# A gate half without its join, output additions moved to GpSimd, and all four output squares on ScalarE, in the feed-forward stage of an adaLN block

## What was changed

- Unit (0, 1), gate half, is now added to `acc` by VectorE, between (0, 2) and (0, 3); it was copied to `second` by ScalarE and joined by GpSimd. The up half keeps its copy and its join. The silu waits for VectorE's (0, 3) directly.
- All four squares are done on ScalarE; the mean squares of tiles 2 and 3 by `bn_stats`, `bn_aggr` and a multiply-add on VectorE are gone. The root takes one `tensor_scalar` where it took two.
- The four output additions (`output`) go from VectorE to GpSimd, two each after the product of windows 1 and 2. `o_tmp` has four buffers, and the scaling of tiles 2 and 3 no longer waits for additions.
- In the last step GpSimd adds while VectorE scales.

```diff
@@ buffers
-            second = [sb(f"second{i}", [P, 2, TOK], F32) for i in range(2)]
+            second = [sb(f"second{i}", [P, TOK], F32) for i in range(2)]
-            o_tmp = [sb(f"o_tmp{i}", [P, D], F32) for i in range(2)]
+            o_tmp = [sb(f"o_tmp{i}", [P, D], F32) for i in range(NT)]
             def freed_by_act(unit):
-                return unit[0] == "gu" and unit[3] < 2
+                return unit[0] == "gu" and (unit[3] == 0 or unit[2:] == (1, 1))
@@ GpSimd
-                    join(span, n, j, 0)
-                    join(span, n, j, 1)
+                    join(span, n, j)
                     multiply(n, j)
                     if j == 0 and ending is not None:
-                        root(ending)
+                        root(ending[0])
+                    if j in (1, 2) and ending is not None:
+                        for a in (2 * j - 2, 2 * j - 1):
+                            output(ending[0], ending[1], a)
...
+                def output(t, i, a):
+                    pool.wait_ge(yn_done, NT * t + a + 1)
+                    fence(pool)
+                    pool.tensor_tensor(x1[i][:, a, :], x1[i][:, a, :], o_tmp[a][:], ALU.add).then_inc(o_done, 1)
@@ ScalarE
                 def window(span, n, j, reused, ending=None):
                     evict(span, n, j, 0, 0, reused)
-                    evict(span, n, j, 0, 1, reused)
                     if j:
                         high(n, j - 1, reused)
                     evict(span, n, j, 1, 0, reused)
...
                     evict(span, n, j, 1, 1, reused)
                     if j == 0 and ending is not None:
                         square(ending, 1)
-                    silu(n, j)
+                        square(ending, 2)
+                    silu(span, n, j)
+                    if j == 0 and ending is not None:
+                        square(ending, 3)
@@ VectorE
                     evict(span, n, j, 0, 2)
-                    if ending is not None and j == 1:
-                        for a in range(2, NT):
-                            mean_square(ending[0], a)
+                    evict(span, n, j, 0, 1)
                     if finishing:
                         scaled(ending[0], ending[2], 2)
                     evict(span, n, j, 0, 3)
...
                     evict(span, n, j, 1, 2)
-                    if finishing:
-                        output(ending[0], ending[1], 2)
...
                     evict(span, n, j, 1, 3)
-                    if ending is not None and j == 0:
-                        for a in range(2, NT):
-                            output_statistics(ending[0], a)
-                        for a in range(2, NT):
-                            output_aggregate(ending[0], a)
-                    if finishing:
-                        output(ending[0], ending[1], 3)
...
                     if ending is not None and j == 1:
-                        t, i, b = ending
                         for a in range(2):
-                            scaled(t, b, a)
-                        for a in range(2):
-                            output(t, i, a)
+                            scaled(ending[0], ending[2], a)
```

More of the change, by code:

```diff
@@ L1468, in adaln_block @@
             ss = sb("ss", [P, NT], F32)
-            yst = sb("yst", [P, 2, 6], F32)
-            ymv = sb("ymv", [P, 2, 2], F32)
             ms = sb("ms", [P, NT], F32)
             rrms = sb("rrms", [P, NT], F32)
-            o_tmp = [sb(f"o_tmp{i}", [P, D], F32) for i in range(2)]
+            o_tmp = [sb(f"o_tmp{i}", [P, D], F32) for i in range(NT)]
             bank = [ps(f"bank{i}", [P, TOK], F32) for i in range(BANKS)]
@@ L1489, in adaln_block @@
             ss_done = sem("ss_done")
-            yst_self = sem("yst_self")
-            ymv_self = sem("ymv_self")
-            meansq_done = sem("meansq_done")
             ms_self = sem("ms_self")
@@ L1654, in root @@
                 def root(t):
-                    pool.wait_ge(ss_done, 2 * t + 2)
+                    pool.wait_ge(ss_done, NT * t + NT)
                     fence(pool)
[L1658 to L1662, removed]
+                    pool.tensor_scalar(ms[:], ss[:], 1.0 / D, RMS_EPS, ALU.mult, ALU.add).then_inc(ms_self, 1)
+                    pool.wait_ge(ms_self, t + 1)
                     fence(pool)
@@ L1670, in low, with join @@
                     pool.tensor_tensor(act_part[1][:, j % 3, :], acc[j % 3][:, 1, :], act_part[0][:, j % 3, :].bitcast(F32), ALU.subtract).then_inc(act_lo, 1)
-                def join(span, n, j, w):
-                    pool.wait_ge(act_freed, span.act_freed(("gu", j, w, 1)))
-                    pool.wait_ge(dve_freed, span.dve_freed(("gu", j, w, 3)))
+                def join(span, n, j):
+                    pool.wait_ge(act_freed, span.act_freed(("gu", j, 1, 1)))
+                    pool.wait_ge(dve_freed, span.dve_freed(("gu", j, 1, 3)))
                     fence(pool)
-                    pool.tensor_tensor(acc[j % 3][:, w, :], acc[j % 3][:, w, :], second[j % 2][:, w, :], ALU.add).then_inc(summed, 1)
+                    pool.tensor_tensor(acc[j % 3][:, 1, :], acc[j % 3][:, 1, :], second[j % 2][:], ALU.add).then_inc(summed, 1)
                 def multiply(n, j):
                     pool.wait_ge(silu_done, IC * n + j + 1)
-                    pool.wait_ge(summed, 2 * (IC * n + j) + 2)
+                    pool.wait_ge(summed, IC * n + j + 1)
                     fence(pool)
                     pool.tensor_tensor(acc[j % 3][:, 1, :], acc[j % 3][:, 0, :], acc[j % 3][:, 1, :], ALU.mult).then_inc(mul_done, 1)
+                def output(t, i, a):
+                    pool.wait_ge(yn_done, NT * t + a + 1)
+                    fence(pool)
+                    pool.tensor_tensor(x1[i][:, a, :], x1[i][:, a, :], o_tmp[a][:], ALU.add).then_inc(o_done, 1)
                 def window(span, n, j, ending=None):
@@ L1706, in steady @@
                     for j in range(EARLY_J):
-                        window(span, t + 1, j, ending=t)
+                        window(span, t + 1, j, ending=(t, i))
                 def closing(t, i, b):
@@ L1713, in closing @@
                     root(t)
+                    for a in range(NT):
+                        output(t, i, a)
                 bodies(pool, opening, steady, closing)
@@ L1814, in evict @@
                         if j >= 2:
-                            act.wait_ge(summed, 2 * (IC * n + j - 2) + w + 1)
+                            act.wait_ge(summed, IC * n + j - 1)
                         elif reused:
-                            act.wait_ge(summed, 2 * IC * n)
+                            act.wait_ge(summed, IC * n)
                     fence(act)
                     o = g * OT + w * IC + j
-                    to = acc[j % 3] if g == 0 else second[j % 2]
-                    act.activation(to[:, w, :], span.bank(unit)[:], ACT.Copy, scale=gsc[:, o:o + 1]).then_inc(act_freed, 1)
+                    to = acc[j % 3][:, w, :] if g == 0 else second[j % 2][:]
+                    act.activation(to, span.bank(unit)[:], ACT.Copy, scale=gsc[:, o:o + 1]).then_inc(act_freed, 1)
                 def high(n, j, reused):
@@ L1831, in high, with silu @@
                     act.activation(act_part[0][:, j % 3, :], acc[j % 3][:, 1, :], ACT.Copy).then_inc(act_hi, 1)
-                def silu(n, j):
-                    act.wait_ge(summed, 2 * (IC * n + j) + 1)
+                def silu(span, n, j):
+                    act.wait_ge(dve_freed, span.dve_freed(("gu", j, 0, 3)))
                     fence(act)
@@ L1930, in evict @@
                         dve.wait_ge(act_freed, span.act_freed(("gu", j, w, 0)))
+                    elif (w, g) == (0, 3):
+                        dve.wait_ge(dve_freed, span.dve_freed(("gu", j, 0, 1)))
                     else:
@@ L1936, in evict @@
                     dve.scalar_tensor_tensor(out=a, in0=span.bank(unit)[:], scalar=gsc[:, o:o + 1], in1=a, op0=ALU.mult, op1=ALU.add).then_inc(dve_freed, 1)
[L1938 to L1955, removed]
                 def scaled(t, b, a):
@@ L1959, in scaled @@
                     dve.wait_ge(gb_loaded, (b + 1) * DMA)
-                    if a >= 2:
-                        dve.wait_ge(o_done, NT * t + a - 1)
                     fence(dve)
-                    dve.scalar_tensor_tensor(out=o_tmp[a % 2][:], in0=ps_y[a][:], scalar=rrms[:, a:a + 1], in1=gate_of[GB][:],
+                    dve.scalar_tensor_tensor(out=o_tmp[a][:], in0=ps_y[a][:], scalar=rrms[:, a:a + 1], in1=gate_of[GB][:],
                                              op0=ALU.mult, op1=ALU.mult).then_inc(yn_done, 1)
[L1966 to L1969, removed]
                 def window(span, n, j, following=None, ending=None):
```

## The computation

```python
x = L0_attn_x                                   # (4, 1024, 512) float32
h = layernorm(x) * (1 + ca) + sa
x = x + ga * attn(h, Wq, Wk, Wv, Wo)            # 16 heads, T = 1024
h = layernorm(x) * (1 + cb) + sb
# feed forward, I = 1408, weights FP4 with one scale per group of 128 inputs
gate_up = einsum('bsh,oh->bso', h, w_gu)        # 512 inputs = 4 groups, 2 * 1408 outputs
gate, up = gate_up[..., :I], gate_up[..., I:]
y = einsum('bsi,hi->bsh', silu(gate) * up, w_down)
rms = sqrt(mean(y * y, axis=-1, keepdims=True) + 1e-6)
return x + gb * (y / rms)
```

## Baseline

| What | Value |
|---|---|
| median of 3 runs | 1816.67 us (1811.74 to 1817.64) |
| the profiled execution's own time | 1814.05 us |
| its span in the trace | 1812.3 us |
| TensorE matmul (PE) busy | 1727.4 us, 95% |
| VectorE (DVE) busy | 1203.4 us, 66% |
| ScalarE (ACT) busy | 864.4 us, 48% |
| GpSimd (POOL) busy | 842.9 us, 47% |
| granted TensorE clock, mean | 0.981 |

### One profiled run, no edit

One profiled execution on the slowest core, in us unless ns is written; L12 is line 12 of the kernel. 1 busy time (PEld: TensorE's weight loads), 2 busy tenths in 40 slices (PEclk: granted clock), 3 DMA queues, 4 the chain that ended last, 5 costly groups with the idle time before them and its releaser, 6 DMA issues. The chain is left out here.

```text
span 1812.3 us, 30825 instructions
## 1 busy us (share of the span) xinstructions
PE 1727.4 (95%) x9682; PEld 1198.4 (66%) x9682; DVE 1203.4 (66%) x2664; ACT 864.4 (48%) x1646; POOL 842.9 (47%) x836
## 2 busy tenths in 40 slices
PE   8999999979999999999999889999999999999996
PEld 7786787755555555555555457777777777777775
DVE  5746678567777777777777445666666666666664
ACT  2322332245555555555555435545454545454553
POOL 3100000044444445444444425766666666666675
PEclk8999999989999999999999999999999999999998
DMA  7556655655555555554454215020202020202000
GB/s 282 198 192 225 228 193 173 205 115 137 124 134 138 122 129 136 128 126 114 123 127 105 84 60 142 24 77 25 77 24 76 24 77 24 76 24 76 1 24 24
DMA packets 156445, 198.85 MB, mean 110 GB/s; under 512 B 14322, under 2 KB 80882, under 8 KB 155774
## 3 DMA queue, kind: packets, MB, share of 16 engines
q1 hardware_dynamic: 155774, 196.48, 38.1%
q10 hardware_dynamic: 512, 0.53, 0.1%
HBM read 117.78 MB, written 78.66 MB: 108 GB/s over the span
## 5 line engine op out<-in xcount | busy, mean ns | idle before, releaser
L1318 ACT ACTIVATE probsT<-ps_st 128x512 f32<-128x512 f32 (+3 forms) x768 | 337.0, 492 | 280.0 <-PE ps_st L1179 235.2
L1742 PE MATMUL bank<-h_part,guT 128*128 128x512 f32 x1408 | 391.8, 399 | 21.7 <-DVE acc L1936 15.1
L1936 DVE SCALAR_TENSOR_TENSOR acc<-bank,gsc,acc 128x512 f32<-128x512 f32 x352 | 263.7, 749 | 185.8 <-ACT acc L1821 124.6
L1742 PEld LDWEIGHTS bank<-h_part,guT 128*128 128x128 f32 x1408 | 261.4, 189 | 99.7 <-DVE acc L1936 32.1
L1751 PE MATMUL ps_y<-dnT,act_part 128*128 128x512 f32 x1056 | 298.4, 395 | 14.1 <-POOL act_part L1670 8.3
L192 DVE CUSTOM_DVE_ANT_0 ps_r<-ps_r,lower 128x128 f32<-128x128 f32 (+1 forms) x480 | 224.9, 512 | 112.6 <-PE ps_r L179 108.9
L1677 POOL TENSOR_TENSOR acc<-acc,second 128x512 f32<-128x512 f32 x176 | 232.0, 1325 | 144.2 <-DVE acc L1936 142.8
L1179 PE MATMUL ps_st<-qstack,kstack 98*128 98x512 f32 (+2 forms) x768 | 285.3, 389 | 7.4 <-DMA qstack<-cT 6.2
L179 PE MATMUL ps_r<-kstack,qstack 96*128 96x512 f32 (+1 forms) x720 | 240.2, 365 | 0.0
L1179 PEld LDWEIGHTS ps_st<-qstack,kstack 98*128 98x128 f32 x768 | 143.9, 190 | 145.3 <-issue 70.2
L1751 PEld LDWEIGHTS ps_y<-dnT,act_part 128*128 128x128 f32 x1056 | 195.9, 188 | 66.6 <-POOL act_part L1670 13.1
(11 more groups left out here) (160 smaller groups left out, 2071.1 us busy)
## 6 DMA issues: line engine op xcount, KB each, us to landing
qstack<-q_hi SPq DMA_DIRECT2D x64, 256.0 KB, 4.4
kstack<-k_hi SPq DMA_DIRECT2D x64, 256.0 KB, 5.7
xh<-in_L_attn_x_dram SPq DMA_DIRECT2D x32, 256.0 KB, 4.8
q_hi<-qk_out SPq DMA_DIRECT2D x32, 256.0 KB, 2.3
q_lo<-qk_out SPq DMA_DIRECT2D x32, 256.0 KB, 2.6
k_hi<-qk_out SPq DMA_DIRECT2D x32, 256.0 KB, 2.0
k_lo<-qk_out SPq DMA_DIRECT2D x32, 256.0 KB, 2.4
v_rows<-v_out SPq DMA_DIRECT2D x32, 256.0 KB, 2.0
```

Source lines behind the costliest of these rows:

```text
L1318: act.activation(probsT[blk % RING][:, h, at:HALF], ps_st[u % RING][:, at:HALF], ACT.Exp).then_inc(exp_done, 1)
L1742: ins = pe.matmul(span.bank(unit)[:], guT[:, g, o:o + P], h_part[y][:, g, :], start=(y == 0), stop=(y == 1))
L1936: dve.scalar_tensor_tensor(out=a, in0=span.bank(unit)[:], scalar=gsc[:, o:o + 1], in1=a, op0=ALU.mult, op1=ALU.add).then_inc(dve_freed, 1)
```

## A guess before measuring

The feed-forward stage was taken as bound by TensorE, with gains only at step edges. Seven edges at -1.4 us (-10 us), opening -1 us and end -0.5 us made -11.5 us: 1805 us, range 1799 to 1813 us.

## Measured

Run time stayed within half a per cent, up by 0.17%.

The kernel after took 1818.1 us, the median of 20 runs (1813.34 to 1821.18), beside 1815.6 us before, the median of 20 runs. The ratio is 1.0017, with a 95% interval of 1.0010 to 1.0024. The profiled executions have spans of 1812.3 us before and 1816.2 us after.

A forecast was written before the change was run, and what follows sets the result against it.

The forecast's parts named there:

- seven step edges: Windows 1 and 2 of each step: TensorE's bank wait of 1.5 us goes, less 0.1 us loss; -10 us over seven.
- an opening: Opening windows, with no down projection to hide the readers: one GpSimd join less each, -1 us.
- an end: Kernel's end: one square more, no statistics, four GpSimd additions of 1.3 us behind overlapped scalings; -0.5 us.
- 0.1 us of loss: Before window 2's first down quarter: what remains of the added squares' delay after most is made up.
- the delay through the squares: Window 0's two added ScalarE squares, about 0.65 us each, delay window 1's ScalarE read 1.3 us, TensorE's about 0.9 us.
- The strongest other side: Five VectorE reads every window and delayed ScalarE at the edge: new waits over 2.5 us a step, 1825 us.
- Contention: At the step edge, VectorE's two output additions take 3.31 us beside GpSimd's work.

## Afterwards

### Why the prediction was wrong

The prediction was 1805 us with a range of 1799 to 1813 us: seven step edges at -1.4 us each, an opening at -1 us and an end at -0.5 us. A step edge is where the end of one step of 512 tokens is worked off within windows 0 to 2 of the next. Measured were 1818.1 us, 0.17% slower than before.

**The main cause: a transfer behind the output stores in SyncE's order.** The additions on GpSimd end 5.0 us later in a step than they did on VectorE. The four output stores wait for them, and in three steps the load of the attention gate for the next batch stands behind those stores. In one of them it was issued at 1565.91 us where it had been issued at 1560.87 us, and VectorE, which had waited 0.8 us for it, now waited 5.2 us. TensorE ran out of banks for 3.8 us three times, 11.4 us in all, and went on at half clock for some microseconds each time, which cost another 7.3 us. With that one load moved ahead of the stores, and nothing else changed, the kernel took 1799.03 us, 0.87% less than the kernel before (ratio 0.9913, interval 0.9894 to 0.9932) and some 19 us less than the kernel after. The same move in the kernel before changed nothing (1815.04 against 1813.71 us, ratio 1.0006, interval 0.9995 to 1.0017). With the additions back on VectorE instead, TensorE's wait was gone as well, and the kernel took 1808.94 us (ratio to before 0.9966). With the additions alone moved to GpSimd, in the kernel before, it took 1840.92 us (1.0150).

**The step that failed** is the sum over the edges, with the additions counted as free once they are on GpSimd; in the place of that nothing, the runs showed that the load held back behind them costs 18.7 us over three steps. I had asked only what VectorE's early freedom is worth to TensorE's banks. I had not followed the additions' own outputs: to the stores, and from there to what SyncE issues next. The rows for it were in the trace of before: the gate load 0.91 us behind the end of the last addition, and VectorE's wait of 0.8 us for it after the projection, so that the slack left was a few microseconds at most and 5.0 us were about to be spent.

**The edge itself was sized too low.** I had -1.5 us for TensorE's wait on a bank that VectorE reads late, behind two additions, and 0.1 us of loss ahead of the first quarter of the down projection in window 2. In the step edges that begin at 1621.61 us before and at 1628.60 us after, the way from the first transpose to that quarter went from 20.07 to 19.33 us, and from there to the first attention projection from 10.84 to 8.87 us: -2.7 us. In the kernel with the gate load moved ahead, the three steps that it had held up went from 90.8 or 90.9 us before to 87.9 or 88.0 us. The wait for VectorE's late read, 1.50 us, did go, and the delay through the squares is real (TensorE waits 0.71 us for ScalarE's first read in window 1, and three times 0.17 or 0.18 us for VectorE's). But a wait of 0.24 us in the transposes went, and the wait for the down projection's input fell from 0.83 to 0.21 us, which I had not counted.

**The other steps, without a gate load, gained only 0.7 to 1.9 us.** There the loads of the second gate and of x stand behind the stores. VectorE waited 1.93, 2.22 and 3.62 us for x in them, where it had not waited before, and TensorE 0.21, 0.50 and 1.88 us for VectorE behind that. The late additions are behind this too, but not only by SyncE's order: x goes into the buffer that the stores read, so its load waits until they are done, wherever it stands. The move of the first gate's load left these waits of VectorE at 2.1 to 3.6 us. In two of these steps TensorE also waited 0.99 and 0.88 us for ScalarE's first read of window 3; that was not followed further.

**Opening and end.** The opening gained nothing: the first turn starts at 1166.67 us, against 1166.65 us. At the end, it is 15.5 us from the start of the last twelve matmuls to the end of the span, against 15.3 us before, where I had forecast 0.5 us less for the squares, the statistics and the overlapped additions together. Those matmuls took 4.46 us at a lower clock, against 3.04 us. With them at full speed, in the kernel with the early gate load, it is 14.1 us: the shorter end is there, larger than forecast, and was eaten by the clock.

**The strongest other side** that I named, VectorE's five reads making new waits of over 2.5 us a step, did not come about: TensorE's waits for VectorE's reads of the gate and up units fell from 16.5 to 6.1 us over the whole stage. The side that came about, a late transfer, I had not named.

**Contention was read rightly.** Two additions on VectorE took 3.31 us beside GpSimd at a step edge, and 0.69 us each at the kernel's end, where GpSimd had nothing to do, so much of their cost was the neighbour. The Trainium skill, page "SBUF — State Buffer", section "Who interferes with whom", says that a DVE instruction with two SBUF inputs contends with a GpSimd instruction that reads SBUF, and that one with at most one SBUF input does not, outside its two-port modes. The traces agree: the addition with both inputs in SBUF is the one that stretched, and the scaling with one input in PSUM took 0.73 to 0.75 us at all times.

### What to carry to other kernels

When an operation is moved to a slower or busier engine, follow its result as well as the engine that is relieved: to the store that waits for it, and then to every transfer that stands behind that store in the issuing engine's order. A load that no matmul waits for in the trace can still have only a few microseconds of slack, and here its place in the order, behind the stores, decided whether it kept them. Put loads that are ready to go ahead of stores that wait for results; here that move was worth nothing before the change and some 19 us after it. It is open only to a load into a buffer that those stores do not read.

### What the runs showed of the hardware that was not expected

- A wait of TensorE costs more than its length. Behind each of the three waits of 3.8 us the granted clock was at the lower level, 1.2 GHz, for a few microseconds (0.50 from 1572 to 1576 us, and 0.73, 0.55 and 0.57 as means of the 6 us behind each), and together this cost about 7.3 us on top of 11.4 us.
- A cluster of shorter waits can be followed by it too. With the additions back on VectorE, waits of about 0.76, 0.68 and 0.82 us came within 6 us at every step edge but the last. Behind two of these six clusters the granted clock fell (means of 0.61 and 0.66 over 4 to 5 us, and behind the first four matmuls in 1.91 us instead of 1.09 us), and these two steps took 91.7 and 91.6 us; behind the other four it stayed at 1.00, and the steps took 89.9 to 90.7 us. The same wait of about 2.63 us ahead of the last twelve matmuls was followed by 3.04 or 3.05 us for them in the traces of before, of both kernels with the early load and of the one with the additions alone moved, and by 4.46 and 4.61 us in those of after and of the one with the additions back on VectorE; what makes the difference was not tried.
- Relieving GpSimd also relieves VectorE: with one join less per window on GpSimd, the two additions on VectorE took 2.48 us instead of 3.31 us.
